# Layer 1 with the upper channels' numerator and denominator in one tile, and its later steps on pairs of chunks

**Profile.** One profiled execution on the slowest core, in us unless ns is written; L12 is line 12 of the kernel. 1 busy time (PEld: TensorE's weight loads), 2 busy tenths in 40 slices (PEclk: granted clock), 3 DMA queues, 4 the chain that ended last, 5 costly groups with the idle time before them and its releaser, 6 DMA issues. The chain is left out here.

```text
span 2154.7 us, 24456 instructions; the slowest of 8 cores (2123.4 to 2154.7 us)
## 1 busy us (share of the span) xinstructions
PE 1543.0 (72%) x8996; PEld 1046.3 (49%) x8996; DVE 1662.5 (77%) x1702; ACT 902.5 (42%) x1765; POOL 441.6 (20%) x296
## 2 busy tenths in 40 slices
PE   0888899994378878787476765757295766329898
PEld 0555567772378878787343332212284555212222
DVE  5898745551499999999599972647685999878995
ACT  1677744541145545464264430000222555535542
POOL 1556512210000000000322210000342555411220
PEclk9999899997698989898678887878597878656768
DMA  8555447773487675756688848999332343254542
GB/s 281 177 187 181 150 130 186 177 182 109 107 203 183 162 188 138 185 143 174 103 213 239 240 141 194 250 239 257 101 98 81 152 148 137 117 196 158 184 141 64
DMA packets 255081, 360.51 MB, mean 167 GB/s; under 512 B 25130, under 2 KB 184303, under 8 KB 249711
## 3 DMA queue, kind: packets, MB, share of 16 engines
q1 hardware_dynamic: 164083, 264.56, 44.0%
q10 hardware_dynamic: 78336, 50.35, 8.4%
q0 software_dynamic: 12544, 44.05, 7.5%
HBM read 226.11 MB, written 132.79 MB: 167 GB/s over the span
## 5 line engine op out<-in xcount | busy, mean ns | idle before, releaser
L722 PE MATMUL dw_p<-dw_it,dw_tt 128*128 128x128 f32 x2304 | 297.0, 297 | 142.1 <-DMA dw_it<-u 79.3
L722 PEld LDWEIGHTS dw_p<-dw_it,dw_tt 128*128 128x128 f32 x2304 | 292.9, 212 | 146.8 <-DMA dw_it<-u 82.7
L828 DVE SCALAR_TENSOR_TENSOR dw_vo<-dw_vi,dw_wv,dw_vo 128x1024 f32<-128x1024 f32 x192 | 305.4, 1592 | 6.0
L228 POOL TENSOR_TENSOR np_xs<-np_xt,np_xs 128x1024 fp32r<-128x1024 f32 x64 | 169.6, 2653 | 299.6 <-ACT np_xs L350 171.4
L618 DVE TENSOR_TENSOR dw_tt<-dw_mask,dw_tw 128x6192 f32<-128x6192 f32 x24 | 158.3, 6600 | 55.9 <-DMA dw_wv<-in_qkv_dw_w 54.5
L1042 PE MATMUL bc_p<-bc_z,bc_wc 128*32 128x256 f32 x2304 | 144.6, 417 | 66.4 <-DVE bc_z L1083 66.4
L1083 DVE STREAM_TRANSPOSE bc_z<-bc_xp 128x1536 f32<-128x1536 f32 x64 | 179.9, 2891 | 2.0 <-DMA bc_xp<-d 1.9
L1218 PE MATMUL ap_p<-ap_vt,ap_pw 96*96 96x512 f32 x256 | 131.4, 679 | 61.7 <-DVE ap_xo L1280 60.3
L761 ACT ACTIVATE dw_vo<-dw_vi,dw_wv 128x1024 f32<-128x1024 f32 x24 | 43.8, 1825 | 260.9 <-DMA dw_vi<-u 232.8
L1042 PEld LDWEIGHTS bc_p<-bc_z,bc_wc 128*32 128x32 f32 x2304 | 78.0, 120 | 132.9 <-DVE bc_z L1083 61.4
L400 DVE BATCH_NORM_STATS2 np_bn<-np_xt 128x6 f32<-128x512 f32 x192 | 119.8, 678 | 22.7 <-DMA np_xt<-in_x_tiles 22.6
(11 more groups left out here) (365 smaller groups left out, 3616.2 us busy)
## 6 DMA issues: line engine op xcount, KB each, us to landing
np_xt<-in_x_tiles SPq DMA_DIRECT2D x64, 768.0 KB, 5.1
u<-np_ut SPq DMA_DIRECT2D x32, 1024.0 KB, 5.7
dw_it<-u SPq DMA_DIRECT2D x48, 512.0 KB, 8.6
d<-dw_ot ACTq DMA_DIRECT2D x24, 1024.0 KB, 5.4
bb_d<-wb_bb SPq DMA_DIRECT2D x16, 1024.0 KB, 3.9
wf_bb<-bb_d SPq DMA_DIRECT2D x16, 1024.0 KB, 6.1
bc_xp<-d SPq DMA_DIRECT2D x100, 144.0 KB, 7.7
bc_xp<-d POOLq DMA_DIRECT2D x48, 288.0 KB, 7.6
```

Of the source, the lines that this page charges most:

```text
L228: nc.gpsimd.tensor_tensor(xs[:, n % NS, 1, 0:3:2, :], tile_of(n)[:, 0:3:2, :], plain(xs[:, n % NS, 0, 0:3:2, :]), ALU.subtract).then_inc(l ...
L722: last = mm(po[k % NBANK][:, c * W:(c + 1) * W], tt[:, n % NT, 3 * at + dx, 0:H], it[:, n % 2, at, dx:dx + W], start=dx == 0, stop=dx == 2 ...
L828: nc.vector.scalar_tensor_tensor(vo[:, h], src, w, vo[:, h], ALU.mult, ALU.add).then_inc(tapped, 1)
```

**Starting point.**

| what | value |
|---|---|
| median of three runs | 2152.25 us (2150.03 to 2154.15) |
| profiled execution | 2156.55 us, its span 2154.7 us on the slowest core |
| spans of the eight cores | 2123.4 to 2154.7 us |
| busy share of the span | TensorE 72%, weight loads 49%, VectorE 77%, ScalarE 42%, GpSimd 20% |
| stages by their first GpSimd instruction | bc 1044, ap 1304, os 1530, wb 1638, wf 1887 us |
| VectorE's costliest line in wb and in wf | the scan, 16 of 128x2052, 71.9 us each |
| VectorE's waits in ap | 62.5 us that the profile puts down to nothing it shows, 25.7 us for the load of t |

**Reference program.**

```python
def wkv_scan(w, u, k, v):
    def step(carry, kv_t):
        p, q, o = carry
        kt, vt = kv_t
        no = jnp.maximum(o, u + kt)
        A = jnp.exp(o - no)
        Bw = jnp.exp(u + kt - no)
        y = (A * p + Bw * vt) / (A * q + Bw)
        no2 = jnp.maximum(w + o, kt)
        A2 = jnp.exp(w + o - no2)
        B2 = jnp.exp(kt - no2)
        return ((A2 * p + B2 * vt, A2 * q + B2, no2), y)
...
k, v, r = (jnp.einsum('btc,dc->btd', xs, W) for W in (Wk, Wv, Wr))
x_bi = 0.5 * (wkv_scan forward + wkv_scan backward)
h = jax.nn.sigmoid(r) * x_bi
mu = jnp.mean(h, axis=-1, keepdims=True)
var = jnp.var(h, axis=-1, keepdims=True)
h = (h - mu) * jax.lax.rsqrt(var + LN_EPS) * ln_g + ln_b
out = jnp.einsum('btc,dc->btd', h, Wo)
```

**Change tried.**

- bc: the tie rule of the ranking is applied by GpSimd with a select instead of by VectorE with a mask; GpSimd also adds; VectorE compares one step ahead and reduces one step behind.
- t is stored with rows of 512 bytes for each channel and row group and loaded in one transfer of 4 KB pieces for each 1,024 positions, instead of 12 transfers of 512-byte pieces.
- os, wb, wf: three rows instead of four for denominator and numerator: lower denominator, lower numerator, and one row that holds the upper denominator in partitions 0 to 63 and the upper numerator in 64 to 127. The products of the upper key and the upper value become one.
- wf: after the division, two chunks share three rows: the lower channels of each, and one row with the upper channels of both. Addition, gate, mean, variance, norm, projection and residual work on such pairs.

```diff
-                dve.wait_ge(cmp, 5 * i + 2)
-                nc.vector.tensor_tensor(eq[:, :, :, :], eq[:, :, :, :], tj, ALU.mult).then_inc(cmp, 1)
-                dve.wait_ge(cmp, 5 * i + 3)
-                nc.vector.tensor_tensor(gt[:, :, :, :], gt[:, :, :, :], eq[:, :, :, :], ALU.add).then_inc(cmp, 1)
...
+                last = nc.gpsimd.affine_select(out=eq[:, i % 2], in_=eq[:, i % 2], compare_op=ALU.is_gt, fill=0.0, base=RJ * i,
+                                               pattern=[[0, 2], [1, RJ], [-1, CPG]], channel_multiplier=0)
...
+                nc.gpsimd.tensor_tensor(gt[:, i % 2], gt[:, i % 2], eq[:, i % 2], ALU.add).then_inc(joined, 1)
...
-                act.dma_start(t[s], xt[:, s % 2, :, :].rearrange("p q n -> p (q n)")).then_inc(stored[s % 2], 16)
+                for b in range(2):
+                    act.dma_start(t[s, b].rearrange("(q p) w -> p q w", p=128), xt[:, s % 2, :, b * W:(b + 1) * W]).then_inc(stored[s % 2], 16)
...
-                for q in range(NLT):
-                    m, p = divmod(16 * q, HALF)
-                    act.dma_start(tt[p:p + 16, j % NI, m, :].rearrange("p (r w) -> p r w", w=W), tv[b0, b1, q]).then_inc(t_loaded[j % NI], 16)
+                act.dma_start(tt[:, j % NI], tv[j // 2, j % 2]).then_inc(t_loaded[j % NI], 16)
...
+def weigh_bonus(nc, dn, fb, eu, sums):
+    nc.vector.scalar_tensor_tensor(dn[:, 0:2], fb[:, 0:2], eu[:, 0, :], sums[:, 0:2], ALU.mult, ALU.add)
+    return nc.vector.scalar_tensor_tensor(dn[:, 2], fb[:, 2], eu[:, 1, :], sums[:, 2], ALU.mult, ALU.add)
...
-        fb = st.sb("fb", [128, 2, 2, 2, CH + 1])
-        sums = st.sb("sums", [128, 2, 2, CH + 1])
+        fb = st.sb("fb", [128, 2, 3, CH + 1])
+        sums = st.sb("sums", [128, 3, CH + 1])
...
+            def sums_of(m):
+                h = hh[:, m % NH]
+                pe.wait_ge(h_done, m + 1)
+                wait(pe, msq_done, m)
+                for e in range(2):
+                    mm(pm[:, e, :], one[:, :], h[:, e, :], True, False)
+                    last = mm(pm[:, e, :], ones_of[:, e], h[:, 2, :], False, True)
+                last.then_inc(mean_done, 1)
+                pe.wait_ge(hsq_done, m + 1)
...
+                for e in range(2):
+                    mm(pq[:, e, :], one[:, :], hsq[:, e, :], True, False)
+                    last = mm(pq[:, e, :], ones_of[:, e], hsq[:, 2, :], False, False)
+                last.then_inc(st_done, 1)
+                pe.wait_ge(msq_done, m + 1)
+                for e in range(2):
+                    last = mm(pq[:, e, :], minus[:, :], msq[:, e, :], False, True)
+                last.then_inc(var_done, 1)
+            def project(m):
+                h = hh[:, m % NH]
+                pe.wait_ge(hn_done, m + 1)
+                wait(pe, x_done, m)
+                for e in range(2):
+                    mm(po[:, e, :], wo[:, 0, 0:LO], h[:, e, :], True, False)
+                    mm(po[:, e, :], w_into[:, e], h[:, 2, :], False, True)
+                for e in range(2):
+                    mm(po[:, 2, :], w_out[:, HI - HI * e:HI - HI * e + LO], h[:, e, :], e == 0, False)
+                mm(po[:, 2, :], w_pair[:, :], h[:, 2, :], False, True).then_inc(o_done, 1)
+            for n in range(NCH + 4):
+                if pairs(n, 2):
+                    sums_of((n - 2) // 2)
+                if pairs(n, 3):
+                    project((n - 3) // 2)
...
-            for n in range(NCH + 4):
+            for n in range(NCH + 5):
                 if has(n):
                     scan(n)
...
-                if has(n, 1):
-                    both_ways(n - 1)
-                if has(n, 2):
-                    gated(n - 2)
-                if has(n, 3):
-                    normed(n - 3)
-                if has(n, 4):
-                    residual(n - 4)
+                if pairs(n, 4):
+                    residual((n - 4) // 2)
+                if pairs(n, 2):
+                    both_ways((n - 2) // 2)
+                    gated((n - 2) // 2)
+                if pairs(n, 3):
+                    normed((n - 3) // 2)
```

More of the change, by code:

```diff
@@ L1085, in turn, with compare @@
                     last.then_inc(turned, 1)
-            def order(i):
+            def compare(i):
                 js = slice(RJ * i, RJ * i + RJ)
@@ L1119, in _ @@
                     dve.wait_ge(flagged, 2)
+                if s:
+                    count_up(s - 1)
+                if s + 1 < NS:
+                    wait(dve, ranked, s)
+                    compare(s + 1)
                 turn(2 * s + 1)
@@ L1122, in _ @@
                     dve.wait_ge(flagged, 1)
-                order(s)
+            count_up(NS - 1)
 def attend(nc, attn_d, rank_d, gate_sums, projt, x, d, t, x1, stat1):
@@ L1355, in split_matrix @@
     nc.vector.tensor_tensor(parts[:, 1], w[:, :, :], plain(parts[:, 0]), ALU.subtract).then_inc(sem, 1)
[L1358 to L1380, removed]
@@ new lines, in column_product, with split_product @@
+def column_product(nc, out, w, at, column):
+    nc.tensor.matmul(out, w[:, 0, at], column[:, 0], start=True, stop=False, skip_group_check=True)
+    return nc.tensor.matmul(out, w[0:HI, 1, at], column[0:HI, 1], start=False, stop=True, skip_group_check=True)
+def split_product(nc, out, parts, at, xs, start=True, stop=True, more=None):
+    mm = nc.tensor.matmul
+    mm(out, parts[:, 0, 0, at], xs[:, 0], start=start, stop=False, skip_group_check=True)
+    mm(out, parts[:, 0, 0, at], xs[:, 2], start=False, stop=False, skip_group_check=True)
+    mm(out, parts[:, 1, 0, at], xs[:, 0], start=False, stop=False, skip_group_check=True)
+    if more:
+        mm(out, more[0], more[1], start=False, stop=False, skip_group_check=True)
+    mm(out, parts[:, 0, 1, at], xs[:, 1], start=False, stop=False, skip_group_check=True)
+    return mm(out, parts[:, 1, 1, at], xs[:, 1], start=False, stop=stop, skip_group_check=True)
@@ L1383, in gather, with gather_tiles @@
 def gather(nc, dst, rows, index, sem):
+    nc.gpsimd.indirect_dma_start(out=dst, out_offset=None, in_=rows,
+                                 in_offset=bass.IndirectOffsetOnAxis(ap=index, axis=0)).then_inc(sem, 16)
+def gather_tiles(nc, dst, rows, index, sem):
     for tile in range(2):
-        nc.gpsimd.indirect_dma_start(out=dst[:, tile, :], out_offset=None, in_=rows,
-                                     in_offset=bass.IndirectOffsetOnAxis(ap=index[:, tile:tile + 1], axis=0)).then_inc(sem, 16)
+        gather(nc, dst[:, tile, :], rows, index[:, tile:tile + 1], sem)
@@ L1487, in _ @@
             pool.wait_ge(indices, 16)
-            gather(nc, xg[:, 0], rows, idx[:, 0], loaded[0])
+            gather_tiles(nc, xg[:, 0], rows, idx[:, 0], loaded[0])
             nc.gpsimd.memset(plain(decr[:, :]), 0.0).then_inc(blanked, 1)
@@ L1495, in _ @@
                     wait(pool, low, 2 * m)
-                    gather(nc, xg[:, (m + 1) % 2], rows, idx[:, m + 1], loaded[(m + 1) % 2])
+                    gather_tiles(nc, xg[:, (m + 1) % 2], rows, idx[:, m + 1], loaded[(m + 1) % 2])
                     pool.wait_ge(loaded[(m + 1) % 2], 32 * ((m + 1) // 2 + 1))
@@ L1516, in _ @@
             for n in range(NCH):
-                h = n % 2
                 pe.wait_ge(low, n + 1)
                 pe.wait_ge(beside, n + 1)
[L1521 to L1528, removed]
+                x, far = xs[:, n % NX], drr[:, n, :]
+                wait(pe, e_done, n - 2)
+                wait(pe, p_done, n - 2)
+                split_product(nc, ku[n % 3][:, 0, :], pkv, KEY, x, more=(decr[:, 0:LO], far))
+                split_product(nc, ku[n % 3][:, 1, :], pkv, UPPER, x, more=(decr[:, LO:2 * LO], far)).then_inc(k_done, 1)
+                wait(pe, p_done, n - 1)
+                split_product(nc, vl[n % 2][:, :], pkv, VALUE, x).then_inc(v_done, 1)
         @block.scalar
@@ L1614, in _ @@
             dve.wait_ge(small, 4)
-            for o in range(2):
-                last = nc.vector.scalar_tensor_tensor(tot[:, 1, o:o + 1], tot[:, 0, o:o + 1], vb[:, o:o + 1], tot[:, 1, o:o + 1],
+            dve.wait_ge(biased, 1)
+            for o, part in ((0, slice(0, 128)), (1, FIRST)):
+                last = nc.vector.scalar_tensor_tensor(tot[part, 1, o:o + 1], tot[part, 0, o:o + 1], vb[part, o:o + 1], tot[part, 1, o:o + 1],
                                                       ALU.mult, ALU.add)
@@ L1621, in _, with wkv_backward @@
             for side in range(2):
-                nc.vector.tensor_scalar(state[:, side, :, 1:3], tot[:, :, :].rearrange("p s o -> p o s"), sd[:, side:side + 1], None, ALU.mult)
-                last = nc.vector.tensor_scalar(state[:, side, :, 0], top[:, :], sd[:, side:side + 1], sd[:, 2 + side:3 + side], ALU.mult, ALU.add)
+                on, off = sd[:, side:side + 1], sd[:, 2 + side:3 + side]
+                nc.vector.tensor_scalar(state_v[:, side, 0:2], tot[:, :, 0], on, None, ALU.mult)
+                nc.vector.tensor_scalar(state_m[:, side, 0:1], top[:, 0:1], on, off, ALU.mult, ALU.add)
```

(150 more changed lines are left out.)

439 lines of the change are left out of this document (209 added, 230 removed).

**Predicted.** The prediction took VectorE to bound wb, the DMA engines ap, and a ring of dependent steps wf. About 66 us less elsewhere and 88 us more in wf made 22 us slower: 2174 us, range 2100 to 2222.

**Effect.** Change in run time: -1.7%.

The kernel after takes 2124.11 us (median of 10 runs, 2118.18 to 2144.38) beside 2157.77 us before (10 runs). The ratio is 0.9832, interval 0.9796 to 0.9869: it became faster by 1.7%, where 22 us slower was forecast. The medians also hold some runs in which part of the cores had a lower clock; the ratios here, and the runs named singly, leave such runs out, and beside the six quickest of the ten runs before alone (2150.03 to 2158.11 us) the nine quickest after (2118.18 to 2127.79) are 31 us or 1.4% faster, which is the more cautious figure.

The account below looks back on a forecast made before the run.

Parts of the forecast that it names:

- the attention stage: In ap, full DMA engines were to gain from larger pieces of t: 30 us less, an estimate.
- the branch convolution: In bc, two VectorE passes fewer, mostly eaten by small pieces in the store: 5 us less.
- the backward pass: In wb, VectorE's shorter scan and bonus passes were to save about 28 us over 16 chunks.
- the state stage: In os, 3 us less were expected.
- The step that failed: In wf, a pair of chunks was to take 30 to 46 us, likeliest 38.5: 88 us more over eight pairs.
- one ring: In wf, gate, ten products, norm, seven products, residual and next gate wait in turn; no other pair fills TensorE.
- The passes of VectorE and ScalarE: In wf's ring, 9,216 columns a pair at 1.22 us per 1,024 were to make 11 us.
- TensorE's part: In wf's ring, seventeen products were to take 19 us at 1.12 each or 35 at 2.07, by clock.
- The 27.5 us that a pair was to be compared with: In wf before the change, the distance between two scans, taken as the base for the forecast pair.
- the upper end of 46 us a pair: In wf, the longest pair forecast, from a range of 30 to 46 us.
- The way named to the other side: In wf, TensorE keeps its higher clock through the ring, a pair takes 30 us, the kernel about 2106 us.
- The small pieces of t: In bc's store, they were to eat most of what two VectorE passes fewer bring, leaving 5 us.

**Why the prediction was wrong.**

**What made the kernel faster.** The two edits of layer 0 did. With them alone the kernel took 0.982 of the time before, the whole change 0.983, and layer 1's edits alone 1.003. The larger part is the transfer of t: loaded in 4 KB pieces and fewer transfers it cut the attention stage from 226.2 to 201.6 us, and with this edit alone the stage took 201.9. The ranking alone gave a ratio of 0.996 and brought the branch convolution from 259.6 to 245.0 us. In layer 1 the backward pass became 15.3 us shorter and the state stage 2.4, and the forward pass 17.1 us longer, so the shared rows bought nothing in sum.

**The step that failed** is the length of a pair of chunks in the forward pass, and in it the time of TensorE's seventeen products: 38.5 us a pair were forecast, 30.7 were measured. The forecast added 88 us for it, the stage grew by 17.1. These 71 us turned the sign; all gains together came out at 51.2 us where 66 were forecast. That the steps of a pair form one ring, each waiting for the one ahead, was foreseen and was so: gate, ten products, deviation, norm, seven products, residual, next gate. The passes of VectorE and ScalarE in it were forecast at 11 us and took 10.9. That the ring set the pace was shown by exchanging two steps of VectorE's order: with the residual behind the next gate, and the same work, a pair took 27.2 us, the forward pass 255.6 us instead of 284.3, and the kernel 2090.81 us.

What was off is TensorE's part: 38.5 less 11 left 27.5 us for its seventeen products, and they took 19.8. It was priced with the products of the kernel before, where products over 128 rows and over 64 rows alternate: 1.12 us each at the higher clock (1.05 us apart), and some 12 us until the clock rose. The change pads every one of these products to 128 rows with zeros. Then they lie 0.86 us apart at 2.4 GHz, and after each pause of 5.4 to 5.5 us TensorE comes back from 1.2 GHz within 4 to 5 us. So the seventeen took 11.0 and 8.8 us in two bursts, clock and all. With six of the seventeen set back to 64 rows, the same sums at the same places, the ten products of the first burst alone took 19.8 us instead of 11.0, all at 1.2 GHz, a pair 44.0 us, and the kernel 2226.86 us. So the padding, which looked like a detail of the layout, is what kept the pairs from costing over 100 us more. The Trainium skill (TensorEngine Tiling (Array Packing), Key Properties) says that a change of the tiling mode, not of the tile alone, drains TensorE. If products of 64 and of 128 rows run in different modes, which no run here shows, that rule leaves a gap at each change, and the traces agree with such a gap: 2.00 us apart against 1.71 at the lower clock, 1.05 against 0.86 at the higher.

Two numbers around this step were off too. The 27.5 us that a pair was to be compared with lay between two scans of a quick stretch; over eleven chunks a pair took 28.8 us before, and eight pairs of 1.9 us more are 15 us, near the 17.1 measured. And the upper end of 46 us a pair gives 2234 us by the forecast's own sum, where its range ended at 2222.

**The way named to the other side** was that TensorE keeps its higher clock through the ring and a pair takes 30 us. The pair did take about that, by another road: the clock fell twice a pair, but came back soon and the products were shorter. That the length agrees is luck.

**The backward pass** was to give 28 us (its own terms add up to 30) and gave 15.3. The scan fell as forecast, 4.49 to 3.42 us, and the two bonus passes behind it, 73.9 us and there VectorE's costliest group, ahead of the scan's 71.9, fell from 4.69 to 3.77 us a chunk (2.08 and 1.69). That is 2.0 us a chunk, 32 over sixteen. A copy and a second carry took back 0.4 us a chunk, where 0.3 was forecast, and slower casts 0.3, which was not: some 11 us in all. The remaining 5 to 6 us were not traced. The bonus passes stay dear because GpSimd computes beside them. Of the sixteen passes over 1,024 columns in the backward pass, the one without a GpSimd operation beside it took 1.28 us, as they do in the forward pass (1.285), where GpSimd only issues gathers, and the other fifteen took 2.10 to 2.14. The Trainium skill (GPSIMD Engine Reference, Key points) says that GpSimd shares its SBUF interfaces with VectorE and contends with VectorE instructions that have two inputs in SBUF; these durations agree.

**The other terms** came near: the attention stage 24.7 us against 30, whose size no row gave, the state stage 2.4 against 3, the branch convolution 8.8 against 5. The small pieces of t cost the branch convolution's store less than feared: with the new ranking that stage took 248.3 us with them and 245.0 without, and with the old ranking 259.1 with them and 259.6 without.

**What to carry to other kernels.**

Price a new dependent ring by its own instructions: a product's duration and the clock behind a pause belong to the sequence they were measured in, and a change of shape in that sequence can move both. When a small operand is folded into a full-height tile, padding it with zeros can be cheaper than a product with fewer rows. And when steps are batched into pairs, look at what another pair can fill while one waits; here one exchange of order took the forward pass from 284.3 to 255.6 us, below the 267.3 that it had before the pairs.

**What the runs showed of the hardware that was not expected.**

Products of 64 and 128 rows in turn cost more than their spacing. Behind the same pause of 5.5 us TensorE returned to 2.4 GHz 4 to 5 us into a burst of 128-row products, and in a burst with 64-row products it stayed at 1.2 GHz (granted clock 0.50) for all of its 19.8 us, busy throughout. In the kernel before it took some 12 us with such a mix. Why the clock stays down was not shown, and whether the change of height or the 64-row products themselves do it was not tried apart. And loads in pieces of 512 bytes, 12 transfers for each 1,024 positions, made a stage 24 us longer than one load with pieces of 4 KB, at nearly the same DMA share of the whole stage (0.92 and 0.91) but 224 against 251 GB/s; the size of the pieces and the number of transfers were not tried apart. A VectorE pass over two float32 operands of 128x1024 took 1.28 us with GpSimd idle and 2.10 to 2.14 us with a GpSimd operation on two operands beside it.
